# The first four depthwise tap matrices, loaded among the last three images of the pass before

**Trace summary.** The page is one execution under the profiler, slowest core; times in us unless marked ns, Lnnn a source line. Parts: engine busy times, 40 slices in busy tenths (PEclk is TensorE's granted clock), DMA queues, the critical chain, the costliest instruction groups (busy, mean ns, idle before and its releaser), DMA issues. The chain is left out here.

```text
span 2631.9 us, 50695 instructions
## 1 busy us (share of the span) xinstructions
PE 2346.3 (89%) x19130; PEld 1568.1 (60%) x19130; DVE 1622.6 (62%) x2894; ACT 1527.8 (58%) x2824; POOL 244.2 (9%) x160
## 2 busy tenths in 40 slices
PE   2469999999999999969999999688869999999998
PEld 2336665656566666635666666588855555555555
DVE  6777777777777777737777777211105555555555
ACT  4556666666666665427777777211126666666664
POOL 0111313132222222200000000000000000000000
PEclk9989999999999999989999999899889999999998
DMA  6667676767675656426556665799964554555453
GB/s 233 203 222 251 218 239 210 236 206 237 213 244 202 237 200 217 145 90 199 199 190 210 198 196 193 246 382 376 379 219 163 193 182 169 183 185 195 169 175 114
DMA packets 257524, 560.44 MB, mean 213 GB/s; under 512 B 13776, under 2 KB 161744, under 8 KB 256208
## 3 DMA queue, kind: packets, MB, share of 16 engines
q1 hardware_dynamic: 248208, 509.96, 56.9%
q0 software_dynamic: 9152, 48.17, 5.2%
HBM read 386.74 MB, written 171.34 MB: 212 GB/s over the span
## 5 line engine op out<-in xcount | busy, mean ns | idle before, releaser
L680 PE MATMUL pc<-xh,wdh 128*128 128x392 f16 x1536 | 509.3, 332 | 11.6 <-issue 8.4
L680 PE MATMUL pc<-xl,wdh 128*128 128x392 f16 x1536 | 509.9, 332 | 0.0
L680 PE MATMUL pc<-xh,wdl 128*128 128x392 f16 x1536 | 509.1, 331 | 0.0
L625 PE MATMUL pm<-bg,wr 128*128 128x64 f16 x6912 | 262.7, 197 | 96.5 <-DVE pm L475 50.9
L625 PEld LDWEIGHTS pm<-bg,wr 128*128 128x128 f16 x6912 | 250.0, 101 | 146.6 <-issue 98.9
L1140 PE MATMUL pq<-dq,tz 128*128 128x224 f32 x1024 | 212.0, 373 | 56.9 <-issue 33.6
L1140 PEld LDWEIGHTS pq<-dq,tz 128*128 128x128 f32 x1024 | 206.4, 203 | 62.6 <-issue 35.8
L494 DVE SCALAR_TENSOR_TENSOR xg<-pc,xg 128x392 f32<-128x392 f32 x384 | 204.2, 559 | 54.5 <-PE pc L680 45.5
L291 POOL TENSOR_TENSOR xl<-xw,xh 128x1568 f16<-128x1568 f32 x64 | 189.4, 2959 | 342.2 <-ACT xh L389 342.1
L468 DVE SCALAR_TENSOR_TENSOR wdl<-pm,wdh 128x512 f16<-128x512 f32 x192 | 132.1, 688 | 144.4 <-ACT sm L347 76.1
L680 PEld LDWEIGHTS pc<-xh,wdl 128*128 128x128 f16 x1536 | 150.8, 98 | 108.0 <-issue 4.0
(11 more groups left out here) (148 smaller groups left out, 4142.8 us busy)
## 6 DMA issues: line engine op xcount, KB each, us to landing
wr<-wpair SPq DMA_DIRECT2D x252, 512.0 KB, 4.0
vd<-dt SPq DMA_DIRECT2D x32, 1024.0 KB, 6.3
tz<-gd SPq DMA_DIRECT2D x16, 2048.0 KB, 19.1
dq<-vd SPq DMA_DIRECT2D x8, 4096.0 KB, 25.7
od<-ot SPq DMA_DIRECT2D x8, 3584.0 KB, 22.2
hq<-hd SPq DMA_DIRECT2D x32, 896.0 KB, 5.7
wt<-od SPq DMA_DIRECT2D x32, 896.0 KB, 4.8
x1s<-xg POOLq DMA_DIRECT2D x64, 392.0 KB, 3.8
```

What stands on the lines that cost most here:

```text
L625: last = pe.matmul(dst, wr[:, slot, wk, jb * P:(jb + 1) * P], bg[:, gk].rearrange("p (b j) -> p b j", b=GS), start=(n == 0 and jb == 0), s ...
L680: last = pe.matmul(pc[k][:, 0:NT], wk[:, H, PH * cd + k, i, :], xk[:, i, c, k, dy:dy + IMG, :], start=(cd == 0 and wk is wdh and xk is xh) ...
```

**Old kernel.**

| What | Before |
|---|---|
| time, median of three runs | 2637.21 us |
| the profiled execution: its own time, its span | 2633.43 us, 2631.9 us |
| TensorE matmul busy (PE) | 2346.3 us, 89% of the span |
| VectorE busy (DVE), ScalarE busy (ACT) | 1622.6 us, 1527.8 us |
| DMA packets moved | 560.44 MB, mean 213 GB/s |
| `tz` loads | 16 of 2048.0 KB, median 19.1 us from issue to landing |
| `dq` loads | 8 of 4096.0 KB, median 25.7 us |
| `od` stores | 8 of 3584.0 KB, median 22.2 us |

**Computes.**

```python
# x: (32, 256, 28, 28); layer 1 works on the group-normalised x
qkv = einsum('bchw,oc->bohw', _gn(x), qkv_w) + qkv_b
q, k, v = split(qkv, 3)                      # 256 channels each
q, k = _feature_map(q), _feature_map(k)      # relu, square, normalise over the channels
z = einsum('bd,bdn->bn', mean(k), q) + EPS
vkT = einsum('bin,bjn->bij', v * scale, k * scale)
attn = einsum('bij,bjn->bin', vkT, q) / z
attn = attn / rms(attn) * norm_w
dw = conv_general_dilated(v_img, dwc_w, padding='SAME', feature_group_count=256) + dwc_b
x = x + einsum('bdhw,cd->bchw', attn + dw, proj_w) + proj_b
```

**Change tried.** The tap buffers `tz` and their semaphores are allocated around the first two passes instead of in the depthwise pass alone. SyncE issues the first four tap loads in the last slots of `keys_and_values`: loads 0 and 1 in slot 29 (after a wait for the store of `gd`), load 2 in slot 30 and load 3 in slot 31, each ahead of that slot's store of values. The depthwise pass begins with the loads of its first two groups of values, and issues the tap loads from the fifth on as before.

```diff
--- before.py
+++ after.py
@@ -122,8 +122,10 @@
             kc = keep("sb", "kc", [P, 6 * P], F32)
             idm = keep("sb", "idm", [P, P], F32)
             pbc = keep("sb", "pbc", [P, CC], F32)
-            keys_and_values(nc, x1s, hd, vd, kd, gd, lw, rows, l1c, cst, col, mv1, dwc, wh, wl, kc, idm, pbc)
-            depthwise(nc, vd, gd, od)
+            t_in = [keep("sem", f"t_in{k}", None) for k in range(TB)]
+            with nc.sbuf_tensor("tz", [P, TB, TC, 2 * P], F32) as tz:
+                keys_and_values(nc, x1s, hd, vd, kd, gd, lw, rows, l1c, cst, col, mv1, dwc, wh, wl, kc, idm, pbc, tz, t_in)
+                depthwise(nc, vd, gd, od, tz, t_in)
             attention(nc, x1s, hd, kd, od, out, col, wh, wl, kc, idm, pbc)
 
 
@@ -729,7 +731,7 @@
     return ((hi_w, hi_m), (hi_w, lo_m), (lo_w, hi_m))
 
 
-def keys_and_values(nc, x1s, hd, vd, kd, gd, lw, rows, l1c, cst, col, mv, dwc, wh, wl, kc, idm, pbc):
+def keys_and_values(nc, x1s, hd, vd, kd, gd, lw, rows, l1c, cst, col, mv, dwc, wh, wl, kc, idm, pbc, tz, t_in):
 
 
     eps, gavg = col[:, 0:1], cst[:, 0:P]
@@ -828,6 +830,11 @@
                 live, before = kind != "rest", kind != "first"
                 if live and not (isinstance(s, int) and s + 2 >= B):
                     load(s + 2, par)
+                if isinstance(s, int) and B - TB < s < B:
+                    if s == B - TB + 1:
+                        sp.wait_ge(g_out, 16)
+                        load_taps(sp, gd, tz, t_in, 0)
+                    load_taps(sp, gd, tz, t_in, s - (B - TB))
                 if before:
                     store_values(s - 1, 1 - par)
                 if kind in ("first", ""):
@@ -1072,7 +1079,13 @@
             slots(pe, slot, 1)
 
 
-def depthwise(nc, vd, gd, od):
+def load_taps(sp, gd, tz, t_in, u):
+
+    src = bass.AP(gd.tensor, gd.offset + u * TC * GT, [[1, P], [GT, TC], [1, 2 * P]])
+    sp.dma_start(tz[:, u % TB], src).then_inc(t_in[u % TB], 16)
+
+
+def depthwise(nc, vd, gd, od, tz, t_in):
 
 
 
@@ -1080,11 +1093,10 @@
     with ExitStack() as ctx:
         sb = lambda n, s, d=F32: ctx.enter_context(nc.sbuf_tensor(n, s, d))
         sem = lambda n: ctx.enter_context(nc.semaphore(n))
-        tz = sb("tz", [P, TB, TC, 2 * P])
         dq = sb("dq", [P, 2, B, QW, BLK])
         ot = sb("ot", [P, 2, B, QW, NB])
         pd = [ctx.enter_context(nc.psum_tensor(f"pq{k}", [P, 512], F32)) for k in range(8)]
-        t_in, q_in, o_out = [sem(f"t_in{k}") for k in range(TB)], [sem(f"q_in{k}") for k in range(2)], [sem(f"o_out{k}") for k in range(2)]
+        q_in, o_out = [sem(f"q_in{k}") for k in range(2)], [sem(f"o_out{k}") for k in range(2)]
         d_full, act_free, dve_free = sem("d_full"), sem("act_free"), sem("dve_free")
         block = ctx.enter_context(nc.Block())
         TURNS, PAIRS = C // TC, C // 2
@@ -1094,8 +1106,7 @@
         def _(sp):
             def taps(u):
                 need(sp, d_full, TC // 2 * (u - TB + 1))
-                src = bass.AP(gd.tensor, gd.offset + u * TC * GT, [[1, P], [GT, TC], [1, 2 * P]])
-                sp.dma_start(tz[:, u % TB], src).then_inc(t_in[u % TB], 16)
+                load_taps(sp, gd, tz, t_in, u)
 
             def values(q):
                 need(sp, d_full, QW // 2 * (q - 1))
@@ -1109,10 +1120,7 @@
                              ot[:, q % 2].rearrange("p s c j -> p s (c j)")).then_inc(o_out[q % 2], 16)
 
             per = QW // TC
-            taps(0)
             values(0)
-            for u in range(1, TB):
-                taps(u)
             values(1)
             for q in range(QC):
                 if q >= 1 and q + 1 < QC:
```

**After the run.** Run time stayed within half a per cent, down by 0.37%.

The kernel takes 2627.24 us with the change (median of six runs, 2626.04 to 2628.11), against 2636.88 us before (six runs; the 2637.21 us above is the median of the first three of them): 9.6 us less, a ratio of 0.9963 with a 95% interval of 0.9951 to 0.9975. The profiled execution of after took 2626.94 us, with a span of 2625.4 us; its page has nearly the same busy times (PE 2345.1 us) and the same 560.44 MB as before.

What follows compares the result with a forecast made beforehand. The prediction took the depthwise pass as bound by its transfers: 21.7 us taken out, less 6 to 7 us of idle DMA, about 15 us net, with 0 to 2 us added in the first pass; 2621 us, range 2611 to 2631.

Steps and rivals of the forecast that it cites:

- The bound: Depthwise pass: transfers, not TensorE, set its time, so taking out four tap loads (8.39 MB) frees 21.7 us at 386 GB/s.
- The cost of what is added: Last images of the first pass: 8.39 MB more over some 50 us, DMA to about 345 GB/s, costs 0 to 2 us.
- The way in which it might have ended slower: First pass: taps queued ahead of stores hold these back until TensorE stalls and the pass ends late; about 2645 us, slower 0.03.
- the idle time: Early depthwise pass: DMA idles 6 to 7 us until TensorE ends group one, cutting the gain to about 15 us net.

**Why the forecast was right in direction and too high in size.**

**The main cause.** The forecast was 2621 us, with a range of 2611 to 2631, and the kernel took 2627.24 us. The depthwise pass was bound by its transfers, and the change takes 8.39 MB out of it, 21.7 us at 386 GB/s. The kernel became 9.6 us faster (2636.88 to 2627.24 us) because the other part of that time fell idle: the next transfers need buffers that TensorE still reads, and early in the depthwise pass the DMA engines stood still for 8.0 and then for 5.8 us (share 0.01 and 0.02). With half of TensorE's work on the first group left out, and every transfer kept, the kernel with the change took 2615.29 us, 20.3 us less than the kernel before, nearly the whole 21.7 us; the same omission in the kernel before the change gave nothing (2637.18 us, ratio 1.0001).

**The bound was read rightly.** The forecast took the pass as bound by its DMA engines from a share of 1.06, 381 to 386 GB/s, and value loads 31.75 us apart where TensorE needs some 25 us a group. One tap load taken out alone made the kernel 5.3 us faster, as its 2.10 MB at 386 GB/s (5.4 us) say. The rate is at the upper end: over the 159.4 us in which the kernel before goes from its third value load to its eighth, five groups of 12.06 MB, the mean is 378 GB/s, and by it the four loads are 22.2 us.

**The cost of what is added was read rightly.** The forecast put 0 to 2 us on loading 8.39 MB among the last images of the first pass. With these loads added and nothing taken out of the depthwise pass the kernel took 2636.70 us (ratio 1.0002); in the trace of the change the last six `kd` stores of the first pass span the same 67.52 us as before, although its DMA share rises to 1.07 from 1625 to 1650 us. The way in which it might have ended slower, stores held back behind the taps until TensorE stalls, happened in its first half only: a store's issue took 5.86 us instead of 0.38, and TensorE stayed full from 1625 to 1650 us (25.00 of 25 us). The Trainium skill's page "DMA: Bandwidth & Descriptors", section "Rules for kernel authors", advises to issue a transfer early and wait for it late. This case agrees as far as the pass goes that issues early: it kept its 67.52 us.

**The term that was mis-sized is the idle time, 6 to 7 us in the forecast and 13 to 14 us by the trace.** The forecast did see that the third group's values and the first store must wait for TensorE's first group. It took the idle time as the difference of two times, counted from the pass's first issue: TensorE ends the group at 12 + 25 = 37 us, and the transfers allowed before that, two value loads and one tap load, are over after some 30 us. Both were off, and both made the idle time too small. The group ended at 40.5 us: its first matmul came after 13.9 us and not 12 (by then 5.6 MB had moved, and not the 4.19 MB of the first value load alone), and it ran 26.6 us, with a granted clock of 0.79 in the first 6.7 us and of 1.00 (2.4 GHz) from there on, after 0.50 (1.2 GHz) in the 14 us before, in which TensorE stood idle. The transfers took less than 30 us: the two value loads were over 20.7 us after the first issue, at a mean of 405 GB/s, and the tap load took 6.0 us more, 26.7 us in all. So 40.5 - 26.7 = 13.8 us were idle, where the forecast had 37 - 30 = 7.

The forecast also left out that the tap load itself needs a buffer that TensorE has finished with, and was issued only 27.7 us after the first issue. So the transfers stop twice, for 8.0 us (1698.2 to 1706.2 us, 4 GB/s) and for 5.8 us (1712.2 to 1718.0 us, 6 GB/s). By the sum above this moves the idle time and adds nothing to it, since the tap load was over before the group ended. No run tests the two stops one by one.

Against the same stretch before the change, in which the transfers run at 351 to 389 GB/s, 5.0 MB less were moved, worth 13.0 us at 386 GB/s. The sum then is 21.7 - 13.0 = 8.7 us, against 8.1 us by the lengths of the pass and 9.6 us by the timed runs, whose interval spans 6.6 to 12.9 us.

**What that means for the change.** Half of it is enough. With two loads in the first pass, and two in the depthwise pass between the first value loads, the kernel took 2624.89 us (ratio 0.9959, 0.9945 to 0.9973), and its depthwise pass is as long as with four, 270.4 us: the two loads put back run in the time that otherwise stood idle (9621 KB moved in the stretch where the whole change moves 4970). How to get the remaining 11 or 12 us without leaving work out, for instance with a third value buffer beside four tap buffers, wasn't tried.

**What to carry to other kernels.**

Taking a transfer out of a stage that is bound by its transfers gains its transfer time only while the queue has something else that it may move. Before moving several loads ahead, write down when each of the next transfers gets its buffer: what stands in the queue up to the first one that waits for compute, against the time at which compute releases it. Move only as many loads as make these two equal; the rest ride in the gap for free. Here 10.5 MB, 27 us at 386 GB/s, stood against 40.5 us: of the four loads moved, two (10.9 us) could have stayed, and the run that put them back lost nothing.

**What the runs showed of the hardware.**

The first pass bore a DMA share of 1.07 (346 GB/s) beside full matmuls with no measurable loss: with these loads added, and nothing taken out of the depthwise pass, the kernel took 2636.70 us (ratio 1.0002, 0.9993 to 1.0011). Loads and stores of 2 to 4 MB together moved between 354 and 389 GB/s in stretches of 25 us of the depthwise pass, from 1725 to 1900 us; over five groups before the change the mean was 378 GB/s. Two value loads alone moved 405 GB/s over 20.7 us. The Trainium skill's page "DMA: Bandwidth & Descriptors" (section "Bandwidth", the measured table) gives 425 GB/s for 16 MB with the other core of the pair idle, and about 358 GB/s a core when both stream. That table is of loads issued by GpSimd, and here SyncE issues loads and stores. One core runs here: the mean of 378 and the 405 GB/s lie between the two, and no run here shows the case of two cores.
